# Third edge pass of a graph network: weighing in place and shared by three engines, three batches of rows, VectorE's step in another order

**Trace summary.** One profiled execution on the slowest core, in us unless ns is written; L12 is line 12 of the kernel. 1 busy time (PEld: TensorE's weight loads), 2 busy tenths in 40 slices (PEclk: granted clock), 3 DMA queues, 4 the chain that ended last, 5 costly groups with the idle time before them and its releaser, 6 DMA issues. The chain is left out here.

```text
span 8988.0 us, 137581 instructions
## 1 busy us (share of the span) xinstructions
PE 5885.0 (65%) x32642; PEld 4068.4 (45%) x32642; DVE 5885.6 (65%) x17613; ACT 4187.7 (47%) x12362; POOL 5907.3 (66%) x6034
## 2 busy tenths in 40 slices
PE   5776667777688787577776777777764444433336
PEld 3343344554555555344444445555453333333335
DVE  8998788888588887566666799899862222211113
ACT  6897533333477676333333344444433333333332
POOL 7897377775577665177774266666647777577773
PEclk9998867777578777777777899899985555555557
DMA  1333245553244443244443366566521222111111
GB/s 47 111 116 106 73 131 136 136 135 104 75 102 104 113 99 89 73 132 132 132 132 102 127 177 174 170 173 173 173 73 53 53 53 53 40 27 27 27 27 40
DMA packets 518706, 903.05 MB, mean 100 GB/s; under 512 B 149411, under 2 KB 258877, under 8 KB 517564
## 3 DMA queue, kind: packets, MB, share of 16 engines
q0 software_dynamic: 226304, 550.69, 23.5%
q1 hardware_dynamic: 291644, 343.69, 12.6%
HBM read 820.41 MB, written 73.07 MB: 99 GB/s over the span
## 5 line engine op out<-in xcount | busy, mean ns | idle before, releaser
L1292 POOL DMA_INDIRECT all_Y<-table,all_row x3328 | 3250.0, 977 | 1543.0 <-issue 956.0
L1835 POOL DMA_INDIRECT all_Y<-table,all_row x1664 | 1574.0, 946 | 547.5 <-issue 506.8
L1851 PE MATMUL g1e_ps_u<-all_Y,g1e_onehot 128*128 128x128 f32 x1664 | 428.8, 439 | 620.0 <-DMA all_Y<-table,all_row 452.8
L1851 PE MATMUL g2e_ps_u<-all_Y,g2e_onehot 128*128 128x64 f32 x1664 | 406.5, 426 | 641.2 <-DMA all_Y<-table,all_row 592.6
L1343 PE MATMUL be_ps_u<-all_Y,be_onehot 128*128 128x258 f32 x1664 | 655.7, 549 | 258.9 <-DVE all_acc L1556 252.4
L1879 DVE TENSOR_TENSOR all_acc<-all_acc,g1e_ps_u 128x128 f32 x832 | 238.8, 287 | 812.1 <-PE g1e_ps_u L1851 705.7
L1879 DVE TENSOR_TENSOR all_acc<-all_acc,g2e_ps_u 128x64 f32 x832 | 183.6, 221 | 866.3 <-PE g2e_ps_u L1851 759.7
L1343 PE MATMUL a1e_ps_u<-all_Y,a1e_onehot 128*128 128x264 f32 x1664 | 706.1, 554 | 5.1 <-DVE all_acc L1556 3.2
L1851 PEld LDWEIGHTS g1e_ps_u<-all_Y,g1e_onehot 128*128 128x128 f32 x1664 | 370.5, 328 | 678.2 <-issue 339.5
L1851 PEld LDWEIGHTS g2e_ps_u<-all_Y,g2e_onehot 128*128 128x128 f32 x1664 | 370.5, 328 | 677.3 <-issue 349.2
L1343 PEld LDWEIGHTS be_ps_u<-all_Y,be_onehot 128*128 128x128 f32 x1664 | 395.5, 266 | 483.6 <-issue 352.9
(11 more groups left out here) (555 smaller groups left out, 15616.4 us busy)
## 6 DMA issues: line engine op xcount, KB each, us to landing
all_Y<-table,all_row POOLq DMA_INDIRECT x4992
a1e_place_row<-places_dst SPq DMA_DIRECT2D x104, 256.0 KB
a2e_place_row<-places_dst SPq DMA_DIRECT2D x104, 256.0 KB
be_place_row<-places_src SPq DMA_DIRECT2D x104, 256.0 KB
te_place_row<-places_src SPq DMA_DIRECT2D x104, 256.0 KB
all_Y<-lows_dst SPq DMA_DIRECT2D x98, 256.0 KB
all_Y<-codes_dst SPq DMA_DIRECT2D x98, 256.0 KB
all_acc<-lows_src SPq DMA_DIRECT2D x98, 256.0 KB
```

Source lines behind the costliest of these rows:

```text
L1292: pool.indirect_dma_start(out=rows[:, r, k, :], out_offset=None, in_=table, in_offset=bass.IndirectOffsetOnAxis(ap=order.row[:, t * 8 + k: ...
L1835: pool.indirect_dma_start(out=rows[:, r, k, :], out_offset=None, in_=table, in_offset=bass.IndirectOffsetOnAxis(ap=order.row[:, t * 8 + k: ...
L1851: last = pe.matmul(ps_u[u][:, k * width:(k + 1) * width], onehot[b][:, k, :], rows[:, r, k, :], start=True, stop=True)
```

**Timings so far.**

| what | before |
|---|---|
| median of 3 runs | 8972.6 us (8967.23 to 8980.17) |
| profiled execution, its own time | 8990.77 us |
| its span | 8988.0 us |
| granted clock of TensorE, mean | 0.746 |
| busy: VectorE, GpSimd, TensorE, ScalarE | 5885.6, 5907.3, 5885.0, 4187.7 us |
| span of the third edge pass | 5088 to 6556 us |

**Computes.**

```python
q = (h @ Wq + bq).reshape(n, HEADS, HEAD_DIM) * scaling   # n = 6250, 8 heads of 32
k = (h @ Wk + bk).reshape(n, HEADS, HEAD_DIM)
v = (h @ Wv + bv).reshape(n, HEADS, HEAD_DIM)
s = jnp.einsum('ehd,ehd->eh', q[row], k[col])             # 100000 edges
m = jax.ops.segment_max(s, row, num_segments=n)
p = jnp.exp(s - m[row])
denom = jax.ops.segment_sum(p, row, num_segments=n)
attn = p / denom[row]
out = jax.ops.segment_sum(attn[:, :, None] * v[col], row, num_segments=n)
return out.reshape(n, HIDDEN) @ Wo + bo
```

**Patch.** Only the third pass and what makes and takes its data are touched. The value columns are ordered with the heads innermost (the weights of the network are reordered on the way in), the weights are written over the last eight columns of k, right in front of v, and v is weighed where it lies; `summand` goes. TensorE reads weights and values as one stretch of 264 columns. VectorE weighs pairs 0 and 1, GpSimd pair 2, ScalarE pair 3 in 16 activations (2 chunks of 8 heads). The ring holds three batches; a gather waits for the sums of its place rather than for the weighing. VectorE reads window numbers four at a time, twice per batch, one batch ahead, and some additions and the fading stand elsewhere in its step. ScalarE's last scaling behind the loop, the new semaphore and the ring's allocation are left out here.

```diff
@@ -1130,6 +1130,32 @@
         return self.values[j * 8 + chunk - self.first]
 
 
+class Fours(Windows):
+
+
+    def fetch(self, chunk):
+        _, values = self.nc.values_load_multi_w_load_instructions(
+            self.order.window[0:1, bass.ds(chunk + LEAD, 4)], engines=(self.engine_type,), min_val=0, max_val=NW - 1,
+            skip_runtime_bounds_check_because="a window's number is a count of windows, at most WIN")
+        return list(values)
+
+    def load(self, t0):
+
+        if t0 == 0:
+            self.now, self.then = self.fetch(self.first) + self.fetch(self.first + 4), []
+
+    def ahead(self, t, half):
+
+        self.then = self.then + self.fetch(t * 8 + self.first + 4 * half)
+
+    def turn_over(self):
+        self.now, self.then = self.then, []
+
+    def at(self, j, chunk):
+
+        return self.now[chunk - self.first]
+
+
 def aligned(x, multiple):
     return -(-x // multiple) * multiple
 
@@ -1148,15 +1174,16 @@
     guarded, dot, gat = kind in ("gat", "dot"), kind == "dot", kind == "gat"
     CW = C + 2 if gat else C + 1
     R, HC = H * CW, H * C
-    RING = 2 if dot else 4
-    U = RING
+    RING = 3 if dot else 4
+    U = 4
     K9 = 9
     H9 = H * K9
     SEQ = 2 * K9
     ROW = 256
     NODES = 0 if dot else (2 * H if gat else H)
     NARG = 2 if gat else 1
-    BY_DVE = 3 if dot else 4
+    BY_DVE = 2 if dot else 4
+    WEIGHT0 = value_c0 - H
     aside = not dot and beside is None
     NWEIGHT = NARG + (1 if aside else 0)
     with ExitStack() as stack:
...
@@ -1206,10 +1233,18 @@
...
+        def by_head(r, ks):
+            return rows[:, r, ks, value_c0:value_c0 + HC].rearrange("p k (c h) -> p k c h", h=H)
+        def head_weights(r, ks):
+            return bc(rows[:, r, ks, WEIGHT0:value_c0].rearrange("p k (c h) -> p k c h", c=1), [P, 2, C, H])
@@ -1217,7 +1252,7 @@
         def fetched(eng, t, r, pair=None):
 
             if dot:
-                eng.wait_ge(s_rows[r * 4 + pair], t * 16 + (32 - r * 16))
+                eng.wait_ge(s_rows[r * 4 + pair], t // RING * 32 + 32)
             else:
                 eng.wait_ge(s_rows[r], t * 32 + (128 - r * 32))
 
@@ -1269,26 +1304,23 @@
 
             @block.gpsimd
             def _(pool):
-                def weigh_last(t):
+                def weigh_by_pool(t):
                     if lives(t):
-                        b, r = t % 2, t % RING
+                        r, ks = t % RING, slice(4, 6)
                         apart(pool, s_weight, t + 1, s_passed)
-                        apart(pool, s_rows[r * 4 + 3], t * 16 + (32 - r * 16), s_passed)
-                        if t > 1:
-                            apart(pool, s_summed, t * 8 - 8, s_passed)
-                        out = summand[:, b, 6:8, :].rearrange("p k (h n) -> p k h n", h=H)
-                        pool.tensor_tensor(out[:, :, :, 0:C], rows[:, r, 6:8, value_c0:value_c0 + HC].rearrange("p k (h n) -> p k h n", h=H),
-                                           bc(out[:, :, :, C:C + 1], [P, 2, H, C]), ALU.mult).then_inc(s_pooled, 1)
+                        apart(pool, s_rows[r * 4 + 2], t // RING * 32 + 32, s_passed)
+                        pool.tensor_tensor(by_head(r, ks), by_head(r, ks), head_weights(r, ks), ALU.mult).then_inc(s_pooled, 1)
 
                 def gather(t, j):
-                    r = j % RING
+                    r = t % RING
+                    if dot:
+                        weigh_by_pool(t - RING)
                     for k in range(8):
-                        if k == 0 and dot:
-                            weigh_last(t - RING)
-                        if k == 6 and dot and t >= RING:
-                            apart(pool, s_pooled, t + (1 - RING), s_passed)
-                        elif k % 2 == 0 and t >= RING:
-                            apart(pool, s_summand, (t - RING) * BY_DVE + (k // 2 + 1), s_passed)
+                        if k % 2 == 0 and t >= RING:
+                            if dot:
+                                apart(pool, s_summed, (t - RING) * 8 + (k + 2), s_passed)
+                            else:
+                                apart(pool, s_summand, (t - RING) * BY_DVE + (k // 2 + 1), s_passed)
                         pool.indirect_dma_start(
                             out=rows[:, r, k, :], out_offset=None, in_=table,
                             in_offset=bass.IndirectOffsetOnAxis(ap=order.row[:, t * 8 + k:t * 8 + k + 1], axis=0),
@@ -1296,8 +1328,8 @@
 
                 batches(pool, gather)
                 if dot:
-                    weigh_last(NBT - 2)
-                    weigh_last(NBT - 1)
+                    for t in range(NBT - RING, NBT):
+                        weigh_by_pool(t)
 
             @block.tensor
             def _(pe):
@@ -1329,6 +1361,8 @@
                     if not lives(t):
                         return
                     if dot and k >= 6:
+                        pe.wait_ge(s_scaled, t + 1)
+                    elif dot and k >= 4:
                         pe.wait_ge(s_pooled, t + 1)
                     else:
                         pe.wait_ge(s_summand, t * BY_DVE + (k // 2 + 1))
@@ -1340,7 +1374,7 @@
                         wait(pe, s_added, t * 8 + (k - 3))
                     elif k % 2 == 0:
                         wait(pe, s_added, t * 8 + (k - 2))
-                    pe.matmul(ps_u[k % 4][:, 0:R], onehot[b][:, k, :], summand[:, b, k, :], start=True, stop=True).then_inc(s_summed, 1)
+                    pe.matmul(ps_u[k % 4][:, 0:R], onehot[b][:, k, :], rows[:, t % RING, k, WEIGHT0:value_c0 + HC] if dot else summand[:, b, k, :], start=True, stop=True).then_inc(s_summed, 1)
 
                 def flat(t, b):
                     if lives(t):
@@ -1458,6 +1492,9 @@
             def _(act):
                 def weights(t, b):
                     act.wait_ge(s_argument, t + 1)
+                    if dot:
+                        act.activation(rows[:, t % RING, :, WEIGHT0:value_c0].rearrange("p k h -> p h k"), argument[b][:, 0, :, :], ACT.Exp).then_inc(s_weight, 1)
+                        return
                     wait(act, s_summed, t * 8 - 8)
                     out = summand[:, b, :, :].rearrange("p k (h n) -> p h k n", h=H)
                     if aside:
@@ -1466,6 +1503,16 @@
                     act.activation(out[:, :, :, C], argument[b][:, 0, :, :], ACT.Exp, scale=1.0 if guarded else -1.0).then_inc(s_weight, 1)
                     if gat:
                         act.activation(out[:, :, :, C + 1], argument[b][:, 1, :, :], ACT.Exp).then_inc(s_weight, 1)
+
+                def scale_last(t, r):
+                    if lives(t):
+                        act.wait_ge(s_weight, t + 1)
+                        fetched(act, t, r, 3)
+                        for k in range(6, 8):
+                            values = rows[:, r, k, value_c0:value_c0 + HC].rearrange("p (c h) -> p c h", h=H)
+                            for h in range(H):
+                                last = act.activation(values[:, :, h], values[:, :, h], ACT.Copy, scale=rows[:, r, k, WEIGHT0 + h:WEIGHT0 + h + 1])
+                        last.then_inc(s_scaled, 1)
 
                 def turn(t, b):
                     if lives(t):
@@ -1500,6 +1547,7 @@
                     if dot:
                         turn(t + 1, n)
                         mark(t, b)
+                        scale_last(t - 1, (t - 1) % RING)
                         distances(t + 1)
                         fading(t, b)
                         weights(t, b)
...
@@ -1534,6 +1584,12 @@
 
                 def weigh(t, b, r, pair):
                     if not lives(t):
+                        return
+                    if dot:
+                        ks = slice(pair * 2, pair * 2 + 2)
+                        if pair == 0:
+                            dve.wait_ge(s_weight, t + 1)
+                        dve.tensor_tensor(by_head(r, ks), by_head(r, ks), head_weights(r, ks), ALU.mult).then_inc(s_summand, 1)
                         return
                     if pair == 0:
                         dve.wait_ge(s_weight, t * NWEIGHT + 1 if aside else (t + 1) * NWEIGHT)
@@ -1558,10 +1614,15 @@
                 def fade_first(t, b, chunk, j):
                     if not lives(t):
                         return
-                    part = acc[:, bass.ds(windows.at(j, chunk) * R, R)].rearrange("p (h n) -> p h n", h=H)
+                    part = acc[:, bass.ds(windows.at(j, chunk) * R, R)]
                     dve.wait_ge(s_fade, t + 1)
                     wait(dve, s_added, t * 8)
-                    dve.tensor_tensor(part, part, bc(fade[t % len(fade)].rearrange("p (h n) -> p h n", n=1), [P, H, CW]), ALU.mult).then_inc(s_faded, 1)
+                    if dot:
+                        part = part.rearrange("p (c h) -> p c h", h=H)
+                        dve.tensor_tensor(part, part, bc(fade[t % len(fade)].rearrange("p (c h) -> p c h", c=1), [P, CW, H]), ALU.mult).then_inc(s_faded, 1)
+                    else:
```

(55 more changed lines are left out.)

**Outcome.** New time over old: 0.9950, so faster.

The kernel took 8931.2 us (median of 5 runs, 8923.7 to 8939.8) against 8975.6 us before (median of 5): ratio 0.9950, interval 0.9939 to 0.9962. That is faster by 44 us, where 122 us were forecast; 8,931 us lies outside the range of 8,800 to 8,900.

A forecast was written before the change was run, and what follows sets the result against it. The prediction took VectorE's fixed list to bound the third edge pass. Its terms, 86 + 50 - 20 + 6 = 122 us saved, gave a forecast of 8,850 us, between 8,800 and 8,900.

The forecast's parts named there:

- the right sign: Whole kernel: faster, chance 0.92; within 0.2% 0.04, slower 0.04.
- VectorE's fixed list: Third edge pass: VectorE, busy 1,322 of 1,468 us, works through a fixed list each batch; other engines mostly wait for it.
- third weighing gone: VectorE's list, third pass: one of three weighings leaves, 104 of 312 at a mean of 823 ns, 86 us saved.
- VectorE's register reads hidden: Third pass, every second batch: additions wait 1.05 us on issue, 54.8 us in all; hiding the reads saves 50 us.
- scans wait for TensorE, fading moved: After the backward scan: fading and one addition only partly fill the wait for TensorE; 0.2 us a batch, 20 us lost.
- multiplications' waits: on gathers before, on queries after: Third pass: the third batch of rows, together with fewer weighing collisions, may give some 6 us.
- collisions of VectorE's and GpSimd's weighing: Third pass: fewer of these collisions, together with the third batch of rows, may give some 6 us.
- 16 scalings: ScalarE, each batch: 230 ns each, 3.7 us on top of 6.4 us busy, staying near 10 us, under VectorE's 12.9 us.
- The way to a slower kernel: ScalarE: scalings of 388 ns give 12.6 us busy, batches of about 14.6 us, kernel about 9,025 us; slower had chance 0.04.

**Why the prediction was wrong.**

It forecast the right sign and was near in what VectorE gains. It missed a new wait on TensorE, which took 60 us of a gain of about 104.

**The step that failed.** The prediction took VectorE's fixed list as what bounds the pass, and the other engines as ones that mostly wait for it. It set VectorE's 1,322 us of busy time against ScalarE's 662 and GpSimd's 899, and left out TensorE's 1,136 us of the same row. It never looked at TensorE's register reads, and put what they might cost VectorE at nothing.

**The main cause.** TensorE reads its window numbers in one burst ahead of a batch's queries. VectorE got a shorter list and a new way of reading, four at a time and hidden; TensorE kept the old way. As the constant went from 2 to 4 together with the ring, it now reads 32 registers in a row before every fourth batch instead of 16 before every second. In the trace its queries there start 2.00 us after the multiplication that frees their buffer, in a short batch 0.24 us; VectorE's multiplications wait for them, 52.3 us in all, and the fourth batch takes 16.0 us where the two behind it take 12.5 to 12.8. With TensorE's reads alone made four at a time and spread over the batch, the same kernel took 8862.6 us, ratio 0.9883 against 0.9950: 60 us, and the pass's mean batch fell from 13.61 to 13.00 us. On the scale of this result the ratio 0.9883 is 8,871 us, inside the forecast's 8,800 to 8,900.

**Not the doubling alone.** With 16 reads before every second batch, as in the kernel before, the changed kernel still took 8930.4 us (ratio 0.9960), while in the kernel before these 16 reads cost next to nothing. What the timelines show to have changed is the room beside them. Counted from the end of the multiplication that frees the buffer, in the mean of the batches in which TensorE reads (from the timelines), its queries were complete after 2.5 us in the kernel before, and VectorE's list reached the multiplication that needs them after 4.5 us: its own reads and an addition that the change moved away stood in between. After the change the list is there after 3.0 us and the queries are complete after 4.0 us.

**The account.** By VectorE's start-to-start times at each place of its list, times 104 batches, before against after:

| place | forecast | traces |
|---|---|---|
| third weighing gone | -86 | 0.64 us a batch: -66 |
| VectorE's register reads hidden | -50 | 0.71 to 0.13 us: -60 |
| scans wait for TensorE, fading moved | +20 | 1.65 to 1.95 us: +31 |
| multiplications' waits: on gathers before, on queries after | -6, with the collisions | 0.16 to 0.59 us: +44 |
| collisions of VectorE's and GpSimd's weighing | (above) | 0.44 to 0.40 us: -4 |
| wait for the maximum at the batch's end | 0 | 0.71 to 0.82 us: +11 |
| sum | -122 | -44 |

The 0.59 us are those by which two of a batch's four multiplications are late, 0.31 and 0.28 us in the mean of all batches. That row is a net figure: 0.16 us of waits on gathers went (17 us), and 0.59 us of waits on queries came (61 us). The sum of the pass itself is 41 us, from 14.00 to 13.61 us a batch; the rest is rounding and places that are not listed.

**The weighing was mis-sized.** The mean of 823 ns was counted for the weighing that goes. That mean holds the collisions of another one, the batch's first, which in the trace of the kernel before takes 1.58 us in one batch and 0.68 us in the next. The weighing that went took 0.64 us from its start to the next instruction's and never collided: 66 us, not 86.

**Hidden reads are not always a gain.** In the change, hiding VectorE's reads gave the 60 us. But with these reads alone hidden in the kernel before, it gained 13 us (ratio 0.9986): the reads had shifted every second batch out of the collision with GpSimd's weighing, and without them the mean weighing rose from 823 to 926 ns. The collision is real: in the changed kernel, with GpSimd's weighing cut to 8 of 256 columns, VectorE's fell from 873 to 686 ns and the kernel took about 25 us less. The Trainium skill, in "SBUF — State Buffer", section "Who interferes with whom", says that a two-input operation with both inputs in SBUF contends with GpSimd's reads under an exclusive lock; the trace agrees, with VectorE's weighing at 1.79 us beside GpSimd's of 1.27 us and at 0.68 us without it. These are from the timeline of the kernel after:

```profile
5717.49 0.68 DVE L1592 TENSOR_TENSOR all_Y<-all_Y 128x512 f32<-128x512 f32 x1
...
5721.51 1.27 POOL L1312 TENSOR_TENSOR all_Y<-all_Y 128x512 f32<-128x512 f32 x1
5721.56 1.79 DVE L1592 TENSOR_TENSOR all_Y<-all_Y 128x512 f32<-128x512 f32 x1
```

**ScalarE was judged rightly.** Its 16 scalings take 3.96 us a batch (forecast 3.7 us). With 15 of 16 left out the kernel keeps its ratio, 0.9947 against 0.9950. The way to a slower kernel that the prediction named, scalings of 388 ns that make ScalarE set the batch, did not come about: by these 3.96 us they take some 248 ns each, and ScalarE still waits 141.2 us before fading.

**What stays open.** With bursts of 16 in the changed kernel the queries are complete after 2.5 to 2.6 us and VectorE's list needs 3.1 to 3.3 us, so VectorE waits on the queries for 7.9 us only. The kernel still takes as long as with bursts of 32 (ratio 0.9960): the loss shows in VectorE's waits on TensorE at the batch's end (41.0 us against 22.4) and in longer weighings (942 ns against 873). In these batches TensorE begins its last sum 12.8 to 13.0 us after the batch's start, with its reads spread 11.8 to 12.3 us. So a likely reason is that a delay of TensorE early in the batch is still there at its end; this is read from the traces, and no run tried it by itself.

**What to carry to other kernels.**

When one engine's list gets shorter, or a constant that serves several engines changes, go through each of the others: a burst of register reads that an engine could take unseen can come onto the path, and here the profile showed it only as idle time with a wrong releaser. Spreading the reads took the loss away; halving the burst only moved it. A long batch that returns at the period of an unrolled read is a sign of it; a table of batch times by their number modulo the period finds it. And take the price of an instruction that is removed from its own place in the list, not from the mean of its group, since a collision elsewhere can sit in that mean.

**What the runs showed of the hardware.**

Reading registers is dear beside the work it serves: 16 reads held VectorE for about 1.15 us, some 70 ns each (an estimate from the two), and behind TensorE's 32 its queries start 1.76 us later than without (2.00 against 0.24 us), after an idle time of 2.20 us. TensorE's granted clock in the pass was 0.93 before, 0.87 after, and 0.91 with its reads spread. The windows of the kernel after (the row of the pass above names the columns; the last but two is the granted clock), the first 12.3 us of the long batch, the stretch of its two late queries alone, and the two short batches behind it:

```profile
5292.00:5304.30 12.30, 9.43 (x33) 7.11 (x34) 9.66 (x21) 9.99 (x30) 7.48 (x8) 0.72 0.57 164
...
5294.10:5298.80 4.70, 4.69 (x11) 3.78 (x12) 2.48 (x5) 2.73 (x6) 1.37 (x2) 0.50 0.61 178
...
5308.30:5320.70 12.40, 10.43 (x46) 6.93 (x45) 11.83 (x28) 10.19 (x31) 8.91 (x9) 0.95 0.62 180
5320.70:5333.00 12.30, 9.96 (x46) 6.56 (x46) 11.73 (x29) 10.18 (x31) 9.18 (x9) 1.00 0.70 199
```

Behind the idle 2.20 us four query matmuls took 2.07 us at a granted clock of 0.50, the lower of the clock's two levels (1.2 instead of 2.4 GHz), in the short batch 1.13 us at 1.00. So of the 1.33 us that the third multiplication waits in that long batch, 0.94 us are the lower clock by these two rows (an estimate), and the rest is the burst. The low clock alone does not make the wait: in the batch that starts at 5333, without a burst, TensorE was idle for 0.45 us before its queries, they took 1.85 us, and the third multiplication did not wait. No run held the clock up to part the two.
